# Attention scores from one product with Wq Wk^T instead of separate q and k products, in a four-stage hybrid block

## The chip, the core and the metric

The kernel runs on one core of a Trainium2 chip. The metric is the device time of one execution in microseconds (us), the median of several runs. Five engines work from their own in-order queues and meet only at semaphores: TensorE (PE in the profile, its weight loads PEld), VectorE (DVE), ScalarE (ACT), GpSimd (POOL) and SyncE (SP), which here only issues DMAs.

## The reference

Four stages work on x of shape (2, 2048, 256), fp32: a banded attention, a mixture of 8 experts, a linear attention, and the same mixture again. Each is added to x and takes the layer norm of x as input. Only the first is touched:

```python
qkv = x @ W_qkv + b_qkv                      # x: the normalised rows, C = 256
q, k, v = jnp.split(qkv, 3, axis=-1)
scores = jnp.einsum('bid,bjd->bij', q, k) / np.sqrt(C * ATTN_SPAN)
scores = scores * _band_mask(T, ATTN_SPAN, x.dtype)   # j in (i - 64, i]; no softmax
out = jnp.einsum('bij,bjd->bid', scores, v)
return _layer_norm(out, ln_w, ln_b)
```

## The kernel before

The 4096 rows are cut into 8 groups (G) of 4 tiles (GT) of 128 rows. x stays in on-chip memory for the whole attention. Products that must be accurate are made from rounded parts: an operand is split into a high part (fp32r) and the rest, and `multiply` (lines 244 to 254) adds hi*hi, hi*lo and lo*hi, so one product with 256 summed rows is 6 matmuls. The scores and the product with v are plain fp32 matmuls.

For group g, in the order of each engine:

- **TensorE** (`project`, line 741): q and k as four chunks of 128 columns, each 6 matmuls of 512 moving columns, in two banks in turn (banks 2 and 3); then v for four row tiles, each 6 matmuls of 256 columns, two tiles to a bank (banks 4 and 5). Then `turn(g+1)` transposes the normalised rows of the next group into banks 2 and 3; then `scores` and `values` of group g-1, tile by tile, with `turn_1(g-3)` and `logits(g-3)`, which prepare the gate of the next stage, among and behind them.
- **VectorE**: statistics of x for group g+2, `keep_logits(g-4)`, statistics of the attention output of g-2, the variances, `front(g+1)` (the normalised rows), `out_rows(g-2)` (line 536), `shift_of_residual`, `take_v(g)` (line 554: v from the bank, plus bias), `masked(g-1, 0)` and `(g-1, 1)` (line 570: the score times the mask), `left(g+1)` (line 563: the low part of the rows), `masked(g-1, 2)` and `(g-1, 3)`, statistics of the residual.
- **ScalarE**: `take_q_k(g)` (line 406), `normalise_1(g-3)`, `copy_rows(g+1)` (line 398: the high part of the rows), half an expert's weights rounded (line 418), the attention outputs taken (line 425), the turned rows (line 448), the other half of the weights.
- **GpSimd**: the bias of the layer norm added to x, the low parts of two weight pieces, the inverse root (`pow`, line 689) that `out_rows` waits for, and the residual.

Everything is written out by hand: nothing plans the order. Two waits matter. `project` may write a bank of v only when `take_v` has read what stood there; before, both halves wait for reads of the group before:

```python
for h in range(2):
    if g >= 1:
        pe.wait_ge(s_vs, 2 * g + h - 1)
```

And `out_rows(g-2)` on VectorE, which stands ahead of `take_v(g)`, waits for GpSimd's root:

```python
if g >= 2:
    dve.wait_ge(s_rsq, g + 3)
    out_rows(g - 2)
```

Of the kernel before, what the change touches and what calls it, by code (L numbers as in the profile page):

```python
# [22 lines left out]
P = 128  # L23
# [4 lines left out]
GT = 4  # L28
# [20 lines left out]
VW = P + 2  # L49
RSQRT_MAGIC = 0x5F3759DF  # L50
# [57 lines left out]
def program(nc, x, w_qkv, bqkv_cols, b_qkv, ln_w, ln_b, wq_t, bq_cols, wk_t, b_k, wv_t, b_v, wo_t, b_o,  # L108
            wg, bg, w1, b1, w2, b2, consts, out):
    with ExitStack() as ctx:  # L110
        _program(nc, ctx, x, w_qkv, bqkv_cols, b_qkv, ln_w, ln_b, wq_t, bq_cols, wk_t, b_k, wv_t, b_v, wo_t, b_o,
                 wg, bg, w1, b1, w2, b2, consts, out)


def _program(nc, ctx, x, w_qkv, bqkv_cols, b_qkv, ln_w, ln_b, wq_t, bq_cols, wk_t, b_k, wv_t, b_v, wo_t, b_o,
# [18 lines left out]
    with ExitStack() as shared:  # L134
        a_w = [sb(f"a_w_{part}", [P, KC, 3 * D], F32R, c=shared) for part in ("hi", "lo")]
        a_xn = [sb(f"a_xn_{part}", [P, KC, GN], F32R, c=shared) for part in ("hi", "lo")]
        k_t = sb("k_t", [P, 3, KC, GN], c=shared)
# [119 lines left out]
    def attention(logit):  # L257
        G = GROUPS
        with ExitStack() as c:
# [19 lines left out]
            zeros = sb("zeros", [P, ROW], c=c)  # L279
# [27 lines left out]
            s_whi, s_wlo = sem("a_w_hi_ready"), sem("a_w_lo_ready")  # L307
            s_xt, s_xhi, s_xlo = sem("a_xt_psum"), sem("a_xn_hi_ready"), sem("a_xn_lo_ready")
# [19 lines left out]
            def _(sp):  # L328
# [5 lines left out]
                sp.dma_start(w_sb[:, :, :], w_qkv.rearrange("(c p) n -> p c n", p=P)).then_inc(s_w, 16)  # L334
# [55 lines left out]
            def _(act):  # L390
                act.dma_start(bqk[:, :], bqkv_cols[:, 0:2 * KC]).then_inc(s_b, 16)
                act.dma_start(bv_sb[:, :], b_qkv[2 * D:3 * D].partition_broadcast(P)).then_inc(s_b, 16)
# [13 lines left out]
                def take_q_k(g):  # L406
# [43 lines left out]
                act.wait_ge(s_w, 16)  # L450
                act.activation(w_hi[:, :, 0:2 * D], w_sb[:, :, 0:2 * D], ACT.Copy).then_inc(s_whi, 1)
                act.activation(w_hi[:, :, 2 * D:3 * D], w_sb[:, :, 2 * D:3 * D], ACT.Copy).then_inc(s_whi, 1)
                copy_rows(0)
                act.wait_ge(s_b, 16 * 6)
                for g in range(G):
                    take_q_k(g)
# [6 lines left out]
                    round_weights(g, 0)  # L463
                    if g >= 1:
# [20 lines left out]
            def _(dve):  # L485
# [4 lines left out]
                dve.memset(zeros[:, :], 0.0).then_inc(s_zero, 1)  # L490

# [62 lines left out]
                def take_v(g):  # L554
# [3 lines left out]
                    for h in range(2):  # L558
                        dve.wait_ge(s_v, 2 * g + h + 1)
# [1308 lines left out]
```

## Time and profile before

| | |
|---|---|
| median of 3 runs | 976.86 us (976.23 to 979.25) |
| the profiled execution, its own time | 972.14 us |
| its span, first to last instruction | 970.4 us |
| TensorE busy over the span | 850.3 us (88%) |
| VectorE, GpSimd, ScalarE busy | 567.2, 529.9, 437.8 us |
| mean granted TensorE clock | 0.932 |

The attention is the first 184 us of the span, the first mixture ends at about 466 us, and the linear attention lies between there and 674 us. In the rows below, times are microseconds from the start of the span; a row of the timeline that stands for several instructions is marked x2 or x4, and its duration goes from the start of the first to the end of the last. A matmul's record is longer than its share of TensorE, since matmuls are pipelined, so the time of a series is read from start to start. The clock is given as a share of 2.4 GHz: 1.00 is 2.4 GHz and 0.50 is 1.2 GHz.

### The profile page before, as it was taken

Reading aid. Unit: us, or ns where it says so; the run is one execution under the profiler, and the core shown is the slowest. Engines: PE = TensorE matmul, PEld = TensorE weight load, DVE = VectorE, ACT = ScalarE, POOL = GpSimd, SP = SyncE. Lnnn points to the kernel's source line nnn. Section 1 sums busy time; section 2 is a strip of 40 time slices with the busy share of each in tenths; the row PEclk is TensorE's granted clock in tenths of the full one; section 3 lists DMA queues with packets and bytes.
Section 4 is the critical chain, followed back from the end, with each engine's and each line's share of the span. In section 5 each row is a group of like instructions: output and inputs, shape, how many; then the busy total and the mean of one; then the engine's idle time right before and its main releaser. Section 6 shows DMA issues by size and latency. Waiting matters only on the chain. (4 is left out here: it accounts for less than half of the span.)

```text
span 970.4 us, 19874 instructions
## 1 busy us (share of the span) xinstructions
PE 850.3 (88%) x5560; PEld 762.1 (79%) x5560; DVE 567.2 (58%) x1436; ACT 437.8 (45%) x875; POOL 529.9 (55%) x364
## 2 busy tenths in 40 slices
PE   5999998549999999999169998996289999999994
PEld 4899997438999999999147778996279999999993
DVE  6676655665555555555156665773845555555552
ACT  2455553325555555555123332444245555555552
POOL 3488674025787777786212230110057787777863
PEclk9999999569999999999669999996689999999997
DMA  9655456753444444444351004433734544444442
GB/s 308 236 175 174 152 191 225 288 194 64 75 79 79 79 78 79 75 82 60 56 162 42 1 1 187 139 105 137 263 73 73 84 78 78 71 79 77 79 70 35
DMA packets 80770, 111.11 MB, mean 115 GB/s; under 512 B 15200, under 2 KB 67040, under 8 KB 80160
## 3 DMA queue, kind: packets, MB, share of 16 engines
q0 software_dynamic: 27264, 37.82, 24.1%
q1 hardware_dynamic: 42528, 69.93, 20.5%
q10 hardware_dynamic: 10880, 2.11, 1.2%
q8 instruction: 54, 0.88, 0.4%
q14 instruction: 44, 0.36, 0.1%
HBM read 62.62 MB, written 47.22 MB: 113 GB/s over the span
## 5 line engine op out<-in xcount | busy, mean ns | idle before, releaser
L1117 POOL DMA_INDIRECT m_xg<-row_table,m_idx x142 | 157.0, 1106 | 128.0 <-POOLq L896 76.3
L1225 DVE TENSOR_TENSOR m_ht_lo<-m_ht,m_ht_hi 128x512 fp32r<-128x512 f32 x142 | 98.4, 693 | 147.0 <-ACT m_ht L1175 147.0
L1174 ACT ACTIVATE m_ht_hi<-bank 128x512 fp32r<-128x512 f32 x142 | 85.0, 599 | 207.2 <-PE bank L1276 207.2
L1124 POOL DMA_INDIRECT out_x<-m_y_sc,m_idx x71 | 116.8, 1645 | 41.6 <-SPq L1147 22.6
L1124 POOL DMA_INDIRECT sum<-m_y_sc,m_idx x71 | 114.4, 1611 | 41.6 <-SPq L1147 20.7
L247 PE MATMUL bank<-w_hi,m_xt_hi 128*128 x284 | 102.4, 442 | 1.1 <-ACT m_xt_hi L1161 1.1
L247 PE MATMUL bank<-w_hi,m_ht_hi 128*128 x568 | 101.9, 301 | 1.5 <-ACT m_ht_hi L1174 1.5
L1209 DVE TENSOR_TENSOR m_h<-bank,m_b 128x512 f32<-128x512 f32 x142 | 97.0, 683 | 5.6 <-PE bank L252 5.5
L1219 DVE TENSOR_TENSOR m_y<-bank,m_b 128x256 f32<-128x256 f32 x142 | 60.3, 424 | 58.9 <-PE bank L252 57.5
L252 PE MATMUL bank<-w_hi,m_ht_lo 128*128 x568 | 90.5, 281 | 0.0
L252 PE MATMUL bank<-w_hi,m_xt_lo 128*128 x284 | 90.2, 399 | 0.0
L249 PE MATMUL bank<-m_w_lo,m_ht_hi 128*128 x568 | 89.9, 280 | 0.0
L249 PE MATMUL bank<-w_lo,m_xt_hi 128*128 x284 | 89.7, 397 | 0.0
L1276 PE MATMUL bank<-cst,m_h 128*128 128x128 f32 x568 | 86.1, 274 | 0.9 <-DVE m_h L1209 0.9
L1175 ACT ACTIVATE m_ht<-bank 128x512 f32<-128x512 f32 x142 | 84.2, 593 | 0.0
L247 PEld LDWEIGHTS bank<-w_hi,m_ht_hi 128*128 128x128 f32 x568 | 76.5, 190 | 2.1 <-issue 1.9
L252 PEld LDWEIGHTS bank<-w_hi,m_ht_lo 128*128 128x128 f32 x568 | 76.8, 188 | 0.3
L249 PEld LDWEIGHTS bank<-m_w_lo,m_ht_hi 128*128 128x128 f32 x568 | 76.9, 188 | 0.0
L1182 ACT ACTIVATE m_y_sc<-m_y,m_xg 128x256 f32<-128x256 f32 x142 | 72.5, 510 | 3.8 <-DVE m_y L1219 3.8
L1161 ACT ACTIVATE m_xt_hi<-bank 128x256 fp32r<-128x256 f32 x142 | 54.7, 385 | 42.7 <-PE bank L1240 24.0
L1276 PEld LDWEIGHTS bank<-cst,m_h 128*128 128x128 f32 x568 | 65.8, 141 | 2.3 <-DVE m_h L1209 1.9
L1240 PE MATMUL bank<-cst,m_xg 128*128 128x128 f32 x284 | 55.2, 276 | 11.1 <-DMA m_xg<-row_table,m_idx 11.1
(199 smaller groups left out, 1624.3 us busy)
## 6 DMA issues: line engine op xcount, KB each, us to landing
a_stage<-in_w SPq DMA_DIRECT2D x16, 512.0 KB, 4.2
w_low<-a_stage SPq DMA_DIRECT2D x16, 512.0 KB, 2.9
m_w_lo<-w_low SPq DMA_DIRECT2D x4, 2048.0 KB, 15.1
w_lo<-w_low SPq DMA_DIRECT2D x2, 2560.0 KB, 10.1
a_x_sb<-in_x SPq DMA_DIRECT2D x8, 512.0 KB, 9.4
sum<-a_x_sb SPq DMA_DIRECT2D x8, 512.0 KB, 2.9
row_table<-a_rows_sb SPq DMA_DIRECT2D x8, 512.0 KB, 3.7
m_b<-in_b SPq DMA_DIRECT2D x2, 2048.0 KB, 7.5
```

What stands on the lines that cost most here:

```text
L247: pe.matmul(to, hi(k), w_hi(k), start=(k == 0), stop=False)
L249: pe.matmul(to, hi(k), w_lo(k), start=False, stop=False)
L252: mm = pe.matmul(to, lo(k), w_hi(k), start=False, stop=(k == chunks - 1))
L1117: pool.indirect_dma_start(xg[s % RING][:, :], None, table, bass.IndirectOffsetOnAxis(idx[:, s:s + 1], 0)).then_inc(s_g[s % RING], 16)
L1124: pool.indirect_dma_start(total, bass.IndirectOffsetOnAxis(idx[:, s:s + 1], 0), y_sc[s % RING][:, :], None, compute_op=ALU.add).then_inc(s ...
L1174: act.activation(ht_hi[:, :, :], in_bank, ACT.Gelu).then_inc(f_ghi, 1)
L1175: act.activation(ht[:, :, :], in_bank, ACT.Gelu).then_inc(f_gelu, 1)
L1182: act.activation(y_sc[q][:, :], y_sb[:, :], ACT.Copy, scale=xg[q][:, ds(e + D, 1)]).then_inc(f_ys, 1)
L1209: dve.tensor_tensor(h_sb[:, :], bank[1][:, :], b1_sb[:, ds(now, 1), :].rearrange("p a n -> p (a n)"), ALU.add).then_inc(f_hb, 1)
L1219: dve.tensor_tensor(y_sb[:, :], bank[3][:, 0:D], b2_sb[:, ds(before, 1), :].rearrange("p a n -> p (a n)"), ALU.add).then_inc(f_yb, 1)
L1225: dve.tensor_tensor(ht_lo[:, :, :], ht[:, :, :], ht_hi[:, :, :].bitcast(F32), ALU.subtract).then_inc(f_glo, 1)
L1276: mm = pe.transpose(bank[2][:, k * P:(k + 1) * P], h_sb[:, k * P:(k + 1) * P], ident)
```

## The change

The scores are rewritten. With A = Wq Wk^T, q k^T is x A x^T plus terms with the biases. The kernel makes A once, on TensorE, from the transposed weights. In `project` one product A^T x plus a constant vector (`c_sb`) takes the place of q and k; its result is used where k stood, and the normalised rows in full fp32 (`xn_t`, a third copy beside the high and the low part) are used where q stood. The remaining bias term, one number for each key, is made as column 256 of v, whose product is now 258 columns wide, and is added to the score by the instruction that masks it.

- v's four tiles now have a bank each in turn, bank 4, 5, 4, 5, and `take_v` reads them one by one.
- ScalarE gets `keep_rows(g+1)`, two copies of 512 columns, which must be done before `project(g+1)` and before `turn_1(g-3)`.
- `masked` is two instructions for each tile, where it was one for three tiles of four.
- At the start TensorE makes A (4 fp32 matmuls of 256 columns) and 10 products of one column for the vectors before it turns the first rows. 512 KB of transposed q and k weights and 256 KB of v weights are loaded where 768 KB came in one transfer.

```diff
+            xn_t = sb("xn_t", [P, 3, KC, GN], c=c)
+            v_sb = sb("v_sb", [P, 3, GT, VE], c=c)          # VE = D + 2
...
-                def take_q_k(g):
+                def take_k(g):
                     if g >= 2:
                         act.wait_ge(s_s, GT * (g - 1))
-                    for m in range(2 * KC):
-                        act.wait_ge(s_qk, 2 * KC * g + m + 1)
-                        to = q_t[:, g % 2, m, :] if m < KC else k_t[:, g % 3, m - KC, :]
-                        act.activation(to, bank[2 + m % 2][:, :], ACT.Identity, bias=bqk[:, m:m + 1]).then_inc(s_qks, 1)
+                    for m in range(KC):
+                        act.wait_ge(s_qk, KC * g + m + 1)
+                        act.activation(k_t[:, g % 3, m, :], bank[2 + m][:, :], ACT.Identity, bias=c_sb[:, m:m + 1]).then_inc(s_qks, 1)
+
+                def keep_rows(g):
+                    if g >= 3:
+                        act.wait_ge(s_s, GT * (g - 2))
+                    for k in range(KC):
+                        act.wait_ge(s_xlo, KC * g + k + 1)
+                        act.activation(xn_t[:, g % 3, k, :], bank[2 + k][:, :], ACT.Copy).then_inc(s_xt32, 1)
...
                     if g < G - 1:
                         copy_rows(g + 1)
                     round_weights(g, 0)
+                    if g < G - 1:
+                        keep_rows(g + 1)
                     if g >= 1:
                         take_out(g - 1, 0)
...
                 def take_v(g):
-                    for h in range(2):
-                        dve.wait_ge(s_v, 2 * g + h + 1)
-                        dve.tensor_tensor(v_sb[:, g % 3, 2 * h:2 * h + 2, :], bank[4 + h][:, :]...
+                    for t in range(GT):
+                        dve.wait_ge(s_v, GT * g + t + 1)
+                        dve.tensor_tensor(v_sb[:, g % 3, t, :], bank[4 + t % 2][:, 0:VE], bv_sb[:, :], ALU.add).then_inc(s_vs, 1)
...
                 def masked(g, t):
-                        dve.tensor_tensor(sc[:, t % 2, 0:P + SPAN], bank[t % 2][:, 0:P + SPAN],
-                                          cst[:, at:at + P + SPAN], ALU.mult).then_inc(s_ss, 2)
+                    dve.scalar_tensor_tensor(sc[:, t % 2, 0:P], bank[t % 2][:, 0:P], v_sb[:, g % 3, t, D:D + 1], const("mask_own"),
+                                             ALU.add, ALU.mult).then_inc(s_ss, 1)
+                    dve.scalar_tensor_tensor(sc[:, t % 2, P:P + SPAN], bank[t % 2][:, P:P + SPAN], v_sb[:, pb, tb, D:D + 1],
+                                             cst[:, at:at + SPAN], ALU.add, ALU.mult).then_inc(s_ss, 1)
...
                 def project(g):
-                    for m in range(2 * KC):
-                        if m >= 2:
-                            pe.wait_ge(s_qks, 2 * KC * g + m - 1)
+                    pe.wait_ge(s_xt32, KC * (g + 1))
+                    for m in range(KC):
                         cols = slice(m * P, (m + 1) * P)
-                        multiply(pe, bank[2 + m % 2][:, :], lambda k: w_hi[:, k, cols], lambda k: w_lo[:, k, cols],
+                        multiply(pe, bank[2 + m][:, :], lambda k: wa_hi[:, k, cols], lambda k: wa_lo[:, k, cols],
                                  lambda k: xn_hi[:, k, :], lambda k: xn_lo[:, k, :], KC, nothing, s_qk)
-                    for h in range(2):
-                        if g >= 1:
-                            pe.wait_ge(s_vs, 2 * g + h - 1)
-                        for t in (2 * h, 2 * h + 1):
+                    for t in range(GT):
+                        if GT * g + t >= 2:
+                            pe.wait_ge(s_vs, GT * g + t - 1)
+                        rows_t = slice(t * P, (t + 1) * P)
+                        multiply(pe, bank[4 + t % 2][:, 0:VE], lambda k: xn_hi[:, k, rows_t], lambda k: xn_lo[:, k, rows_t],
+                                 lambda k: wv_hi[:, k, :], lambda k: wv_lo[:, k, :], KC, nothing, s_v)
...
+                for k in range(KC):
+                    for f in range(KC):
+                        mm = pe.matmul(bank[0][:, k * D:(k + 1) * D], wqk_t[:, KC + f, k * P:(k + 1) * P], wqk_t[:, f, :],
+                                       start=(f == 0), stop=(f == KC - 1))
+                mm.then_inc(s_alg, 1)
```

TensorE, `project` of group 1 from the last chunk of k on, before (a_qk and a_v are the semaphores that `take_q_k` and `take_v` raise; a_w is the weights, a_xn the rows):

```order
L247 MATMUL bank<-a_xn_hi,a_w_hi 128x512 [waits a_qk]
L247 MATMUL bank<-a_xn_hi,a_w_hi 128x512
L249 MATMUL bank<-a_xn_lo,a_w_hi 128x512 x2
L252 MATMUL bank<-a_xn_hi,a_w_lo 128x512 x2
L247 MATMUL bank<-a_w_hi,a_xn_hi 128x256 [waits a_v]
L247 MATMUL bank<-a_w_hi,a_xn_hi 128x256
L249 MATMUL bank<-a_w_lo,a_xn_hi 128x256 x2
L252 MATMUL bank<-a_w_hi,a_xn_lo 128x256 x2
L247 MATMUL bank<-a_w_hi,a_xn_hi 128x256 x2
L249 MATMUL bank<-a_w_lo,a_xn_hi 128x256 x2
L252 MATMUL bank<-a_w_hi,a_xn_lo 128x256 x2
L247 MATMUL bank<-a_w_hi,a_xn_hi 128x256 [waits a_v]
```

and the same group of the changed kernel, from its first tile of v on:

```order
L250 MATMUL bank<-a_wv_hi,a_xn_hi 128x258 [waits a_v]
L250 MATMUL bank<-a_wv_hi,a_xn_hi 128x258
L252 MATMUL bank<-a_wv_lo,a_xn_hi 128x258 x2
L255 MATMUL bank<-a_wv_hi,a_xn_lo 128x258 x2
L250 MATMUL bank<-a_wv_hi,a_xn_hi 128x258 [waits a_v]
L250 MATMUL bank<-a_wv_hi,a_xn_hi 128x258
L252 MATMUL bank<-a_wv_lo,a_xn_hi 128x258 x2
L255 MATMUL bank<-a_wv_hi,a_xn_lo 128x258 x2
L250 MATMUL bank<-a_wv_hi,a_xn_hi 128x258 [waits a_v]
L250 MATMUL bank<-a_wv_hi,a_xn_hi 128x258
L252 MATMUL bank<-a_wv_lo,a_xn_hi 128x258 x2
L255 MATMUL bank<-a_wv_hi,a_xn_lo 128x258 x2
```

The wait on `take_v` stood twice in a group, ahead of tiles 0 and 2, and stands now ahead of each tile; the ones ahead of tiles 2 and 3 name reads of the same group.

VectorE, group 4 from the output rows on, before:

```order
L536 TENSOR_SCALAR n_sb<-o_sb,a_mean_var,a_rsqrt 128x256 [waits a_residual,a_rsqrts_ready]
L536 TENSOR_SCALAR n_sb<-o_sb,a_mean_var,a_rsqrt 128x256 x3
L528 SCALAR_TENSOR_TENSOR a_shift<-a_mean_var,a_rsqrt 128x4
L560 TENSOR_TENSOR v_sb<-bank,bv_sb 128x512 [waits a_v_psum,a_out_psum]
L560 TENSOR_TENSOR v_sb<-bank,bv_sb 128x512 [waits a_v_psum]
L578 TENSOR_TENSOR sc<-bank,cst 128x128 [waits a_scores_psum]
L581 TENSOR_TENSOR sc<-bank,cst 128x64
L575 TENSOR_TENSOR sc<-bank,cst 128x192 [waits a_scores_psum]
```

and in the changed kernel:

```order
L562 TENSOR_SCALAR n_sb<-o_sb,a_mean_var,a_rsqrt 128x256 [waits a_residual,a_rsqrts_ready]
L562 TENSOR_SCALAR n_sb<-o_sb,a_mean_var,a_rsqrt 128x256 x3
L554 SCALAR_TENSOR_TENSOR a_shift<-a_mean_var,a_rsqrt 128x4
L586 TENSOR_TENSOR v_sb<-bank,bv_sb 128x258 [waits a_v_psum,a_out_psum]
L586 TENSOR_TENSOR v_sb<-bank,bv_sb 128x258 [waits a_v_psum] x3
L602 SCALAR_TENSOR_TENSOR sc<-bank,v_sb,cst 128x128 [waits a_v,a_scores_psum]
L604 SCALAR_TENSOR_TENSOR sc<-bank,v_sb,cst 128x64
L602 SCALAR_TENSOR_TENSOR sc<-bank,v_sb,cst 128x128 [waits a_scores_psum]
L604 SCALAR_TENSOR_TENSOR sc<-bank,v_sb,cst 128x64
```

The place of `take_v` has not moved: it still stands behind the output rows, which wait for GpSimd's root (a_rsqrts_ready).

TensorE at the start of the changed kernel, where row 5 here is the first that the kernel before had (the transposes of the first rows):

```order
L860 MATMUL bank<-a_rows_sb 128x256 [waits a_weights,a_q_k_biases,a_zeroed,a_identity]
L860 MATMUL bank<-a_rows_sb 128x256 x3
L866 MATMUL bank<-bqk,a_rows_sb 128x1 x8
L869 MATMUL bank<-bqk 128x1 x2
L233 MATMUL bank<-cst,a_rows_sb 128x128 [waits a_rows]
L233 MATMUL bank<-cst,a_rows_sb 128x128 x7
L250 MATMUL bank<-a_xn_hi,a_wa_hi 128x512 [waits a_xn_lo_ready,a_xn_hi_ready,a_xn_t_ready,a_small_weights,a_w_lo_ready]
```

Fourteen products now stand ahead of the first transposes, and the first product of `project` waits for the third copy of the rows as well (a_xn_t_ready).

## Rows read from the trace of the kernel before

**Rows 1.** Stretches: length, PE, PEld, DVE, ACT, POOL busy, clock, DMA share, GB/s.
```profile
14.01:24.53 10.52, 10.52 (x49) 8.98 (x50) 7.70 (x24) 2.76 (x4) 7.01 (x4) 1.00 1.09 353
27.66:37.68 10.02, 10.02 (x48) 8.59 (x49) 6.51 (x14) 3.67 (x5) 8.28 (x4) 0.83 0.93 339
45.40:53.94 8.54, 8.54 (x50) 7.53 (x49) 7.42 (x24) 4.09 (x6) 5.14 (x3) 1.00 0.38 125
61.66:70.18 8.52, 8.52 (x50) 7.54 (x49) 7.25 (x33) 4.36 (x7) 5.92 (x4) 1.00 0.55 191
118.50:126.94 8.44, 8.44 (x50) 7.46 (x50) 5.76 (x24) 4.72 (x8) 6.53 (x3) 1.00 0.59 182
137.43:145.87 8.44, 8.44 (x51) 7.46 (x51) 4.46 (x20) 4.75 (x9) 6.24 (x3) 1.00 0.56 184
```

**Rows 2.** Timeline of PE, group 5: start, duration, engine, line, instruction, operands.
```profile
99.58 0.71 PE L247 MATMUL bank<-a_xn_hi,a_w_hi 128*128 128x512 f32 x2
105.15 0.40 PE L247 MATMUL bank<-a_w_hi,a_xn_hi 128*128 128x256 f32 x2
108.02 1.03 PE L230 MATMUL bank<-cst,a_rows_sb 128*128 128x128 f32 x8
```

**Rows 3.** Timeline of DVE, group 5; in brackets the idle time before and its releaser.
```profile
99.77 0.19 DVE L603 TENSOR_TENSOR logit<-bank,bg_sb 128x32 f32<-128x32 f32 x1 [0.42 <-PE bank L827]
104.98 1.38 DVE L536 TENSOR_SCALAR n_sb<-o_sb,a_mean_var,a_rsqrt 128x256 f32<-128x256 f32 x4 [1.20 <-POOL a_rsqrt L689]
106.28 0.16 DVE L528 SCALAR_TENSOR_TENSOR a_shift<-a_mean_var,a_rsqrt 128x4 f32<-128x4 f32 x1
```

**Rows 4.** Timeline of POOL, group 1 and group 5.
```profile
27.70 4.73 POOL L711 TENSOR_TENSOR a_stage<-a_stage,w_hi 128x1024 fp32r<-128x1024 f32 x2 [4.07 <-ACT w_hi L418]
...
102.56 2.38 POOL L689 TENSOR_TENSOR a_rsqrt<-a_var_eps,a_minus_half 128x12 f32<-128x12 f32 x1 [0.61 <-DVE a_var_eps L516]
106.44 2.39 POOL L700 TENSOR_TENSOR n_sb<-n_sb,lw 128x1024 f32<-128x1024 f32 x1 [1.50 <-DVE n_sb L536]
```

**Rows 5.** Timeline of DVE: last work ahead of taking v, groups 0, 1, 2, 3, 6, 7.
```profile
19.79 1.37 DVE L523 TENSOR_SCALAR a_rows_sb<-a_x_sb,a_mean_var,a_rsqrt 128x256 f32<-128x256 f32 x4
30.04 3.51 DVE L523 TENSOR_SCALAR a_rows_sb<-a_x_sb,a_mean_var,a_rsqrt 128x256 f32<-128x256 f32 x4
51.48 1.39 DVE L536 TENSOR_SCALAR n_sb<-o_sb,a_mean_var,a_rsqrt 128x256 f32<-128x256 f32 x4 [0.58 <-POOL a_rsqrt L689]
69.67 0.15 DVE L528 SCALAR_TENSOR_TENSOR a_shift<-a_mean_var,a_rsqrt 128x4 f32<-128x4 f32 x1
124.31 0.15 DVE L528 SCALAR_TENSOR_TENSOR a_shift<-a_mean_var,a_rsqrt 128x4 f32<-128x4 f32 x1
143.47 0.16 DVE L528 SCALAR_TENSOR_TENSOR a_shift<-a_mean_var,a_rsqrt 128x4 f32<-128x4 f32 x1
```

**Rows 6.** Page, part 5: a group of 256 columns read from a bank.
```profile
L1219 DVE TENSOR_TENSOR m_y<-bank,m_b 128x256 f32<-128x256 f32 x142 | 60.3, 424 | 58.9 <-PE bank L252 57.5
```

**Rows 7.** Start of the program: timelines of ACT, PE and DVE, in order of time.
```profile
9.41 1.06 ACT L451 ACTIVATE a_w_hi<-a_rows_sb 128x1024 fp32r<-128x1024 f32 x1 [3.79 <-DMA a_rows_sb<-in_w_qkv]
9.97 1.94 PE L230 MATMUL bank<-cst,a_rows_sb 128*128 128x128 f32 x8 [9.97 <-DVE a_rows_sb L523]
12.58 1.29 DVE L567 TENSOR_TENSOR a_xn_lo<-bank,a_xn_hi 128x512 fp32r<-128x512 f32 x2 [0.85 <-ACT a_xn_hi L404]
25.60 1.08 ACT L404 ACTIVATE a_xn_hi<-bank 128x512 fp32r<-128x512 f32 x2 [3.06 <-PE bank L230]
26.57 2.01 ACT L418 ACTIVATE w_hi<-a_stage 128x1024 fp32r<-128x1024 f32 x2
```

**Rows 8.** Linear attention: PE's idle time before 595.48, and three stretches.
```profile
595.48 1.97 PE L230 MATMUL bank<-cst,b_rows_sb 128*128 128x128 f32 x8 [2.63 <-DVE b_rows_sb L1593]
...
595.00:596.00 1.00, 0.52 (x3) 0.53 (x4) 0.42 (x2) 0.00 (x0) 0.00 (x0) 0.67 1.01 414
598.00:599.00 1.00, 1.00 (x7) 1.00 (x7) 0.23 (x1) 0.62 (x2) 0.00 (x0) 0.62 1.03 414
507.00:508.00 1.00, 0.00 (x0) 0.00 (x0) 0.12 (x1) 1.00 (x3) 0.00 (x0) 1.00 0.00 0
```

More of the change, by code:

```diff
@@ L49 @@
 VW = P + 2
+VE = D + 2
 RSQRT_MAGIC = 0x5F3759DF
@@ L134, in _program @@
     with ExitStack() as shared:
-        a_w = [sb(f"a_w_{part}", [P, KC, 3 * D], F32R, c=shared) for part in ("hi", "lo")]
+        a_wa = [sb(f"a_wa_{part}", [P, KC, D], F32R, c=shared) for part in ("hi", "lo")]
+        a_wv = [sb(f"a_wv_{part}", [P, KC, D + 16], F32R, c=shared)[:, :, 0:VE] for part in ("hi", "lo")]
         a_xn = [sb(f"a_xn_{part}", [P, KC, GN], F32R, c=shared) for part in ("hi", "lo")]
+        sb("a_spacer", [P, EARLY * KC * HID - 2 * KC * (GN + 2 * D + 16)], c=shared)
         k_t = sb("k_t", [P, 3, KC, GN], c=shared)
@@ L785, in values @@
                     pb, tb = before(g, t)
-                    pe.matmul(bank[6 + t % 2][:, 0:D], sc[:, t % 2, 0:P], v_sb[:, g % 3, t, :], start=True, stop=False)
-                    pe.matmul(bank[6 + t % 2][:, 0:D], sc[:, t % 2, P:2 * P], v_sb[:, pb, tb, :],
+                    pe.matmul(bank[6 + t % 2][:, 0:D], sc[:, t % 2, 0:P], v_sb[:, g % 3, t, 0:D], start=True, stop=False)
+                    pe.matmul(bank[6 + t % 2][:, 0:D], sc[:, t % 2, P:2 * P], v_sb[:, pb, tb, 0:D],
                               start=False, stop=True).then_inc(s_o, 1)
@@ L810, in turn_1 @@
                     pe.wait_ge(s_xhi, KC * (last + 1))
+                    pe.wait_ge(s_xt32, KC * (last + 1))
                     if g >= 1:
@@ L829, in logits @@
                     mm.then_inc(s_lg, 1)
+                pe.wait_ge(s_w, 16)
+                pe.wait_ge(s_bqk, 16)
+                for k in range(KC):
+                    for f in range(KC):
+                        mm = pe.matmul(bank[0][:, k * D:(k + 1) * D], wqk_t[:, KC + f, k * P:(k + 1) * P], wqk_t[:, f, :],
+                                       start=(f == 0), stop=(f == KC - 1))
+                mm.then_inc(s_alg, 1)
+                for at, of, col in [(k, 0, KC) for k in range(KC)] + [(KC + k, KC, 0) for k in range(KC)]:
+                    a = at % KC * P
+                    for f in range(KC):
+                        pe.matmul(bank[1][:, at:at + 1], wqk_t[:, of + f, a:a + P], bqk[:, col + f:col + f + 1],
+                                  start=(f == 0), stop=(f == KC - 1))
+                for f in range(KC):
+                    mm = pe.matmul(bank[1][:, 2 * KC:2 * KC + 1], bqk[:, f:f + 1].to_broadcast([P, P]), bqk[:, KC + f:KC + f + 1],
+                                   start=(f == 0), stop=(f == KC - 1))
+                mm.then_inc(s_alg, 1)
                 turn(0)
                 pe.wait_ge(s_wlo, 1)
-                pe.wait_ge(s_b, 16 * 6)
+                pe.wait_ge(s_b, 16 * 5)
                 for g in range(G):
```

97 lines of the change are left out of this document (51 added, 46 removed).

## The prediction

> **What bounds the kernel now.** I read the page first, then the stretches of the attention by group, then the timelines of the four engines over one group, and last the clock. In the attention TensorE is the bound: from the start of `project` to the start of the next transposes it is busy for the whole stretch, at full clock, 8.54 us in group 2 and 8.44 in groups 6 and 7, 10.52 and 10.02 in groups 0 and 1 where the clock is low for a part [rows 1]. Group 5 splits as follows [rows 2]: q and k are 24 matmuls from 99.58 to 105.15, 0.232 us each; v is 24 matmuls to 108.02, 0.120 us each.
>
> The second thing to see is how late VectorE is. In group 5 it is free for `take_v` at 106.28 + 0.16 less the 0.08 by which the next instruction starts inside the record of the one before (106.28 against 104.98 + 1.38), so at 106.36, which is 6.78 us after `project` began [rows 3]. What stands ahead is a chain: logits of the group before, released by TensorE at the end of its round, then statistics, GpSimd's root (2.38 us [rows 4]), the output rows, the shift. Now TensorE needs nothing of `take_v` in the same group, so that lateness costs nothing.
>
> **The change part by part.**
>
> *TensorE's work.* Twelve of the 24 matmuls of 512 columns go: 12 x 0.232 = 2.78 us a group, 22.2 us in eight groups. v's matmuls grow from 256 to 258 columns: by the slope between the two kinds (0.112 us for 256 columns) 0.001 us each, nothing. The nearest rows bound one of them between 0.120 and 0.232 us [rows 2]; I take 0.120, the size it almost has.
>
> *The wait that comes in.* v has one tile to a bank in two banks, so tile 2 waits until tile 0 of the same group has been read. Without a wait TensorE would be there at 2.78 + 1.44 = 4.2 us after the start of `project`. VectorE is there at D, then reads 258 columns (0.42 us, as 256 columns of [rows 6]) and hands over (0.14 us, as from the end of the low rows, 12.58 + 1.29 = 13.87, to `project` at 14.01 [rows 7, 1]). Tiles 2 and 3 take 1.44 us; tile 3's wait is over by then. So the next transposes start at D + 2.0. Queued behind the wait are the transposes, the scores and all that ends in the logits, which release VectorE's next chain: the two engines now wait for each other in turn, and the 2.78 us saved lie inside the stall. D stays as it is, since its chain starts with those logits (or with the masked scores, in groups 1 to 3) at the same distance from `project`.
>
> D from the last work ahead of `take_v` [rows 5, 3] less the start of `project` [rows 1, 2], always less the 0.08, and D + 2.0 against the stretch before:
>
> - group 2: 52.79 - 45.40 = 7.4, 9.4 against 8.54, +0.9
> - group 3: 69.74 - 61.66 = 8.1, 10.1 against 8.52, +1.6
> - groups 4 and 5: 6.8, 8.8 against 8.44, +0.3 each
> - group 6: 124.38 - 118.50 = 5.9, 7.9 against 8.44, -0.5
> - group 7: 143.55 - 137.43 = 6.1, 8.1 against 8.44, -0.3
>
> Together +2.3 us, where TensorE's work alone would have given -16.7.
>
> *Groups 0 and 1.* Group 1: D = 33.47 - 27.66 = 5.8, so 7.8 against 10.02, -2.2; part of that is low clock that now falls on half as many matmuls. Group 0: D was 21.08 - 14.01 = 7.1, now 6.0, because `project` starts 1.1 us later against VectorE's queue (next item): 8.0 against 10.52, -2.5.
>
> *The start.* Before, q/k/v weights (768 KB) had landed by 9.41 and the first transposes ran from 9.97, eight in 1.94 us, 0.24 each at the low clock; the low rows ended 13.87 [rows 7]. Now the 512 KB that make A come first. Two thirds of 9.41 is 6.3, but x comes ahead of both, so I estimate 8.0, between 6.3 and 9.4. Four fp32 products of 256 columns at twice 0.24 make 1.9 us, ten small ones at 0.24 make 2.4, so the transposes end at 8.0 + 4.3 + 1.9 = 14.2. Copies and low rows follow as before, 1.96 us, then the second of the copies of `keep_rows`, 0.6, and the handoff: `project` starts at 16.9 against 14.01, +2.9. With the weights there at 6.3 it is +1.2, at 9.4 it is +4.3.
>
> *`keep_rows`.* Two copies of 512 columns, 1.08 us [rows 7]. Before group 1 nothing covers them: copy of the high rows until 26.7, half of the weights until 27.6, then 1.1 us, so `project` starts at about 28.8 against 27.66, +1.2 (0 to 1.6). From group 2 on scores and values lie between; there I put 0.1 us a group for `turn_1`, which now waits for them, and for the masks in two instructions, +0.7 in all. The copies that go from ScalarE (two of q) are about as long as those that come.
>
> Sum before the clock: +2.3 - 2.2 - 2.5 + 2.9 + 1.2 + 0.7 = +2.4 us.
>
> *The clock.* TensorE's stalls would be D + 0.56 less 4.2: 3.8, 4.5, 3.2, 3.2, 2.3 and 2.5 us in groups 2 to 7. The trace has such gaps. After 2.1 us without matmuls (transposes end about 25.6, `project` at 27.66) the clock fell to 1.2 GHz within the next stretch, whose mean of 0.83 over 10.02 us is 3.4 us low [rows 7, 1]. After 2.63 us it fell near 595.3 and came back near 598.8 [rows 8]. But around 507 to 508 TensorE stood still and the clock stayed at 2.4 GHz [rows 8]. Each fall is 3.4 us at half speed, 1.7 us lost, and it lies on transposes and scores, which nothing covers. Six stalls, two of them longer than any of the gaps just named: I take four falls, +6.8 us (none: 0; all: +10.2).
>
> Sum: +9.2 us on the profiled execution's own 972.14, of which 970.4 is the span: 981.3. The median of the runs shown is 4.7 above that execution, so 976.86 + 9.2 = 986.
>
> **A rule that speaks against it.** In group 1 four rows of `front` took 3.51 us where four take 1.37, and they ran while GpSimd had two subtractions of 2.4 us under way until 32.43: VectorE stood behind GpSimd [rows 5, 4]. The masks read a bank and one table now; in the change they read a bank, a table and a column of v_sb. The Trainium skill, "SBUF — State Buffer", section "SBUF: two separate sides", says that a VectorE instruction with two inputs in SBUF cannot share the port pair with a GpSimd instruction that reads SBUF: the later one waits for the whole of the other. By that rule the third rival below would be the likely case, if the column counts as an input; no row here shows that form beside a busy GpSimd.
>
> **The rivals.**
>
> *TensorE's saving arrives.* If VectorE were at `take_v` by 4.2 us, the groups 2 to 7 would give -16.7 instead of +2.3, and the clock would stay: 976.9 - 16.7 - 2.2 - 2.5 + 4.8 = 960. For it: VectorE waited 0.42 us for TensorE at the head of its chain. Against: that is all its slack, and six times D is 5.9 or more. Half of it, by a VectorE chain that moves up because TensorE reaches the scores earlier, would be 970. 0.08 for both.
>
> *The wait comes in, but the clock holds*: +2.4, 979.3. The gap at 507 speaks for it, the two falls against. It would take at most one fall in six stalls. 0.18.
>
> *GpSimd stops the masks.* In group 5 GpSimd is busy from 106.44 without a gap with operations of 2.4 us, four in a row [rows 4]; the first mask comes about 11 us into the group. If masks and GpSimd took turns, three of the first four would wait up to 2.4 us, some 5 us a group, +30 in six to seven groups on top of 986: 1016. It decides from the first mask that begins behind GpSimd's. Against: one of the three inputs is in PSUM, and a value per row is no stream. 0.10.
>
> *258 columns cost as much as 512*: 12 x 0.11 = 1.3 us behind each stall, +10: 996. 0.04.
>
> **How the numbers follow.** The forecast has 0.60: two to six falls, 982 to 992. A measurement of this kernel tells about 0.3% from no change, 2.9 us, so 973.9 to 979.8 is the same. Faster: 0.08, the first rival. Same: most of the second and a little of the forecast's lower end, 0.17. Slower: 0.75. The range of 8 in 10 leaves out the first rival below and the last two above: 975 to 995.
>
> **What would show it.** A wait of TensorE ended by VectorE's read of v (L586) in groups 2 to 7, 2 to 4.5 us each, some 19 us in all, would show the wait; `project` to transposes at 8 to 10 us as listed, D unchanged. TensorE's busy time in the attention falls by some 20 us less what low clock adds. The first `project` at about 17. Means of the clock below 1.00 in most groups from 2 on. Wrong if those waits are under 1 us (then D moved up), if the masks have durations over 1 us, or if v's matmuls stand more than 0.13 us apart.

## The result, and the profile after

The changed kernel takes 991.46 us (median of 3 runs, 987.57 to 997.99) against 976.86: 1.62% slower, ratio 1.0162, 95% interval 1.013 to 1.0194. Run again beside the experiments below it was 992.67 us (6 runs), ratio 1.0179 (1.0145 to 1.0213). The profiled execution has 987.57 us as its own time, 15.4 above that of the kernel before (972.14).

The head of the page of the changed kernel (span, busy time of each engine, granted clock in 40 slices):

```profile
span 985.8 us, 19782 instructions
PE 848.1 (86%) x5492; PEld 760.3 (77%) x5492; DVE 574.1 (58%) x1482; ACT 435.3 (44%) x875; POOL 528.7 (54%) x364
PEclk8988999657999999999869999997579999999997
```

TensorE has less to do and the kernel is longer. The view that says why is the list of TensorE's waits up to 205 us, which holds the whole attention (line waited at, what ended the wait, us in total, times, longest; four of its lines):

```profile
PE bank L250 <- DVE v_sb L586: 17.9, 8, 4.0
PE bank L860 <- DMA a_rows_sb<-in_w_qk_t: 9.2, 1, 9.2
PE bank L250 <- ACT xn_t L430: 6.0, 2, 3.2
PE bank L810 <- DVE sc L604: 0.7, 2, 0.5
```

The first line did not exist before: 17.9 us of waiting for VectorE's read of v, one wait in each of the eight groups, of which those of groups 0 and 1 are 0.4 and 0.8 us and the other six 1.8 to 4.0. The table has one row for each of the groups 0 to 7, from the start of `project` to the next transposes; columns: stretch, length, busy time of the engines, granted clock of TensorE, share of the DMA engines, GB/s. It answers to [rows 1] and, for group 5, [rows 2]:

```profile
19.05:27.52 8.47, 8.07 (x36) 6.81 (x37) 7.49 (x25) 1.38 (x2) 6.47 (x4) 0.73 1.10 350
31.75:38.50 6.75, 5.97 (x37) 5.26 (x38) 5.85 (x13) 2.18 (x3) 6.71 (x4) 1.00 0.72 249
46.21:56.62 10.41, 7.08 (x39) 6.37 (x38) 7.91 (x26) 2.71 (x4) 6.88 (x4) 0.89 0.48 149
64.88:76.18 11.30, 7.28 (x38) 6.55 (x37) 7.99 (x35) 4.79 (x8) 7.76 (x4) 0.79 0.46 158
87.72:97.46 9.74, 6.93 (x39) 6.23 (x38) 6.42 (x30) 3.46 (x6) 7.50 (x4) 0.89 0.49 162
108.72:118.70 9.98, 7.19 (x38) 6.47 (x38) 6.42 (x30) 3.46 (x6) 7.75 (x4) 0.85 0.48 160
129.59:138.46 8.87, 6.95 (x38) 6.25 (x38) 6.17 (x26) 3.46 (x6) 6.88 (x4) 0.87 0.55 178
149.70:163.48 13.78, 11.96 (x70) 11.00 (x70) 6.93 (x29) 4.79 (x8) 11.06 (x5) 0.88 0.57 191
```

(In group 7 scores come ahead of the next transposes, so its row is longer; to its first scores it takes 8.42 us, against 8.44 before.) In groups 2 to 6 a stretch is 8.9 to 11.3 us long with about 7 us of work in it, where before it was 8.4 to 8.5 and full [rows 1]. One stall from close by, group 4, TensorE's timeline (start, us, line, operation; idle time before it in brackets):

```profile
91.75 0.40 PE L255 MATMUL bank<-a_wv_hi,a_xn_lo 128*128 128x258 f32 x2
94.96 0.56 PE L250 MATMUL bank<-a_wv_hi,a_xn_hi 128*128 128x258 f32 x2 [2.81 <-DVE v_sb L586]
95.31 0.63 PE L252 MATMUL bank<-a_wv_lo,a_xn_hi 128*128 128x258 f32 x2
97.46 1.64 PE L233 MATMUL bank<-cst,a_rows_sb 128*128 128x128 f32 x8
```

and VectorE's, the same group, with GpSimd's row that lies beside the masks:

```profile
93.12 1.38 DVE L562 TENSOR_SCALAR n_sb<-o_sb,a_mean_var,a_rsqrt 128x256 f32<-128x256 f32 x4 [1.20 <-POOL a_rsqrt L717]
94.41 0.15 DVE L554 SCALAR_TENSOR_TENSOR a_shift<-a_mean_var,a_rsqrt 128x4 f32<-128x4 f32 x1
94.48 0.75 DVE L586 TENSOR_TENSOR v_sb<-bank,bv_sb 128x258 f32<-128x258 f32 x2
99.98 0.35 DVE L602 SCALAR_TENSOR_TENSOR sc<-bank,v_sb,cst 128x128 f32<-128x128 f32 x1 [1.85 <-PE bank L799]
...
99.41 2.37 POOL L723 TENSOR_TENSOR a_x_sb<-a_x_sb,lb 128x1024 f32<-128x1024 f32 x1
```

TensorE has the first two tiles of v ready at about 92.1 and stands until VectorE comes to them at 94.48, 6.76 us after the project's start at 87.72. This time from the start of `project` to VectorE's first read of v is the prediction's D, and it is what it was before [rows 3]. Behind the stall the same matmuls are slower: from pair to pair of 258 columns it is 0.43 us (95.31 to 95.74) instead of 0.24, and the record of the eight transposes is 1.64 us long instead of 1.04. The clock in stretches of 1 us around the stall of group 2 shows it:

```profile
53.00:54.00 1.00, 0.00 (x0) 0.00 (x0) 1.00 (x5) 0.00 (x0) 0.25 (x1) 1.00 0.95 322
54.00:55.00 1.00, 0.94 (x5) 0.94 (x6) 0.34 (x2) 0.00 (x0) 1.00 (x1) 0.66 0.91 237
57.00:58.00 1.00, 1.00 (x8) 1.00 (x7) 0.28 (x1) 0.00 (x0) 1.00 (x1) 0.64 0.00 0
58.00:59.00 1.00, 1.00 (x11) 1.00 (x10) 0.00 (x0) 0.76 (x2) 1.00 (x2) 1.00 0.00 0
```

TensorE is idle from 50.7 to 54.06, the clock falls to 1.2 GHz at about 54.3 and is back at 2.4 GHz at about 57.7: 3.4 us low, as the prediction had it, but this happens at each of the six stalls of groups 2 to 7 (1.8 to 4.0 us long), with the same 3.4 us in five of them. In group 3, the longest stall, the clock falls at about 71.4, inside the stall, and is low for 6.8 us; in the second execution of the kernel (changed_again) group 3 is low for 3.4 us too.

The start, TensorE's timeline, to be read beside [rows 7]:

```profile
9.22 3.75 PE L860 MATMUL bank<-a_rows_sb 128*128 128x256 f32 x8 [9.22 <-DMA a_rows_sb<-in_w_qk_t]
12.76 2.13 PE L866 MATMUL bank<-bqk,a_rows_sb 128*128 128x1 f32 x16
15.20 1.07 PE L233 MATMUL bank<-cst,a_rows_sb 128*128 128x128 f32 x8
19.05 1.19 PE L250 MATMUL bank<-a_xn_hi,a_wa_hi 128*128 128x512 f32 x2 [2.78 <-ACT xn_t L430]
```

`project` starts at 19.05 against 14.01. Where the 15.4 us are, then, in the profiled execution against that of before: start +5.0; groups 0 and 1 with what lies between them -2.1 -3.3 +1.1; stretches of groups 2 to 7 +7.9; the stretches between them +4.5 (low clock, and 0.15 us a group ahead of the residual transposes); from the last scores to the last logits +0.6; after the attention +1.6.

### The profile page after: what moved, and what is told of

Same layout as the page of the kernel before. It is cut to its first block and busy times, and to the rows that moved or that the text cites. A ratio compares the mean times of both kernels' runs of the same rounds, so it can differ in the third digit from the quotient of the medians.

```text
span 985.8 us, 19782 instructions
## 1 busy us (share of the span) xinstructions
PE 848.1 (86%) x5492; PEld 760.3 (77%) x5492; DVE 574.1 (58%) x1482; ACT 435.3 (44%) x875; POOL 528.7 (54%) x364
## 5 line engine op out<-in xcount | busy, mean ns | idle before, releaser
L1158 POOL DMA_INDIRECT m_xg<-row_table,m_idx x142 | 159.5, 1124 | 129.0 <-POOLq L937 76.4
L1165 POOL DMA_INDIRECT out_x<-m_y_sc,m_idx x71 | 113.3, 1596 | 42.1 <-SPq L1188 22.0
L1237 DVE TENSOR_TENSOR m_xt_lo<-bank,m_xt_hi 128x256 fp32r<-128x256 f32 x142 | 58.9, 415 | 10.3 <-ACT m_xt_hi L1202 10.2
## 6 DMA issues: line engine op xcount, KB each, us to landing
m_w_lo<-w_low SPq DMA_DIRECT2D x4, 2048.0 KB, 15.5
```

The lines of the kernel that those rows point to most:

```text
L1158: pool.indirect_dma_start(xg[s % RING][:, :], None, table, bass.IndirectOffsetOnAxis(idx[:, s:s + 1], 0)).then_inc(s_g[s % RING], 16)
L1165: pool.indirect_dma_start(total, bass.IndirectOffsetOnAxis(idx[:, s:s + 1], 0), y_sc[s % RING][:, :], None, compute_op=ALU.add).then_inc(s ...
```

## The experiments

A yardstick first. All that stands behind the attention (the two mixtures of experts and the linear attention) has the same code in all kernels here, yet from the first mixture's first transposes to the end it took between 754.9 and 763.0 us over the thirteen profiled executions. So beside each time stands M, the start of these transposes: 214.32 us before, 228.11 and 228.08 in two executions of the changed kernel. M and the ratios agree on which side of the kernel before a run lies. M comes from one execution of each kernel and moves by chance as well: with the start of the changed kernel, the first `project` came at 19.05 to 19.63 us in five executions and at 22.0 and 22.2 in two, and group 1's stretch in the changed code was 6.75 or 8.4 us long by the clock. So the steadiest measure, given where it matters, is the time from the project of group 2 to that of group 7: 92.03 us before, 103.49 and 103.10 in the two executions of the changed kernel. Ratios are against the kernel before on the same chip.

### The changed kernel again

> The changed kernel as it is, beside the kernel before on the chip of these runs, as the measure for the edits above: 1.013 to 1.019 of before by its first runs. Theory (six stalls with a fall of the clock each): 17 to 19 us of TensorE's wait for v up to 205 us, and a project-to-transposes stretch of 8.4 to 11.3 us in groups 2 to 7 again. Rival (the profiled run was a mild one, since two runs were 4 and 10 us longer): waits of over 20 us.

Measured: 1.0179, M 228.08, waits for v 18.1 us in eight times. The stretches of groups 2 to 6 are 10.59, 10.41, 9.48, 9.91 and 8.70 us (57.08 - 46.49 and so on). The profiled run was no exception.

### The clock held over the stall

```
+ if t == 2 and g >= 2:
+     for i in range((25, 31, 21, 21, 13, 12)[g - 2]):
+         pe.matmul(bank[i % 2][:, D:2 * D], xn_hi[:, 0, 0:P], wa_hi[:, 0, :], ...)
  if GT * g + t >= 2:
      pe.wait_ge(s_vs, GT * g + t - 1)
```

> The changed kernel with 123 spare products of 256 columns, whose results nobody reads, ahead of v tile 2 in groups 2 to 7 (25, 31, 21, 21, 13, 12), so that TensorE works through most of the stall; the wait stays. Theory (each stall also costs a stretch at the lower clock, 1.7 us a group): the clock stays at full rate in these groups, and the time falls by 8 to 10 us to 981 to 984 us. Rival (the clock would be low there anyway, or the loss is the wait alone): 990 to 992 us.

Measured: 978.7 us, 1.0063 (1.0042 to 1.0084), M 220.47, so 7.6 us less of M, although its group 1 happened to run at the low clock (8.40 us against 6.75). The whole is 1.1% shorter by the two ratios, some 11 us, of which the attention accounts for these 7.6. Two stretches (groups 3 and 4) and the stall's place in group 4:

```profile
65.51:75.61 10.10, 9.76 (x69) 9.05 (x68) 8.00 (x35) 4.54 (x8) 6.70 (x3) 1.00 0.54 192
86.17:94.95 8.78, 8.48 (x59) 7.79 (x59) 6.42 (x30) 3.27 (x6) 6.66 (x3) 1.00 0.55 169
...
90.44 2.67 PE L784 MATMUL bank<-a_wa_hi,a_xn_hi 128*128 128x256 f32 x21
93.41 0.51 PE L250 MATMUL bank<-a_wv_hi,a_xn_hi 128*128 128x258 f32 x2 [0.30 <-DVE v_sb L586]
```

The clock is 1.00 in groups 2 to 7. VectorE comes to v as late as ever, only the wait is filled with products that nobody reads. Adding 123 products makes the kernel shorter: from the project of group 2 to that of group 7 it is 95.25 us against 103.49, 1.65 us a group, which is the price of a fall (3.4 us at half speed; 2.2 us in group 3, 1.4 to 1.6 in the others). The stretches without the clock are 9.39, 10.10, 8.78, 8.80 and 7.90 us: against before +0.85, +1.58, +0.35, +0.36 and -0.54, where the prediction's list says +0.9, +1.6, +0.3, +0.3 and -0.5. Wait and clock are thereby measured apart.

### The wait alone, in the kernel before

```
- multiply(pe, bank[4 + h][:, (t % 2) * D:(t % 2 + 1) * D], ...)     # two tiles to a bank
+ if GT * g + t >= 2:
+     pe.wait_ge(s_vs, GT * g + t - 1)
+ multiply(pe, bank[4 + t % 2][:, 0:D], ...)                         # one tile to a bank
```

`take_v` reads the four tiles one by one, as in the changed kernel.

> The kernel before with each v tile in a bank of its own, two banks, so that tile 2 waits for the read of tile 0 of its group as in the changed kernel; q, k and their products stay. Theory (the wait costs because the products removed uncover it): TensorE is at tile 2 at 7.0 us after the project's start and VectorE has read tile 0 at 7.2 to 8.6; stalls of 0.4 to 1.6 us in groups 2 to 5, 3.5 us in all, 978 to 982 us. Rival (the wait costs whatever stands ahead of it, 2.8 us a group and the clock): 990 to 1000 us. Rival 2 (no stall at all): 977 us.

Measured: 979.25 us, 1.006 (1.0039 to 1.0081), M 218.37. TensorE's wait for v:

```profile
PE bank L247 <- DVE v_sb L560: 2.2, 3, 1.3
```

against 17.9 in the changed kernel. The clock stays at 1.00 in groups 2 to 7 here, the stall of 1.3 us in group 3 included:

```profile
71.17 0.50 PE L247 MATMUL bank<-a_w_hi,a_xn_hi 128*128 128x256 f32 x2 [1.32 <-DVE v_sb L560]
```

So the same wait, on the same D, costs 4 us of M while q and k stand ahead of it. From project 2 to project 7 this kernel takes 95.42 us, and filled, which has twelve products fewer in each group and the same clock, 95.25: while the wait stands, the twelve products are worth nothing, because VectorE sets the length of the group. Their absence then uncovers a stall that is long enough for the clock to fall, and that is the rest of the loss in these groups. The stretches of groups 2 to 6 are 3.4 us longer in all (9.39, 10.10, 8.95, 8.77, 8.56), somewhat more than the listed waits, since the first matmuls behind a wait take longer too (0.50 us a pair instead of 0.40).

### The wait taken away: v in four banks

```
+ def v_room(t): return bank[(4, 5, 7, 6)[t]][:, 0:VE]
- if GT * g + t >= 2: pe.wait_ge(s_vs, GT * g + t - 1)
+ if g >= 1: pe.wait_ge(s_vs, GT * (g - 1) + t + 1)
+ (tile 2 waits for the outputs, tile 3 for the logits that these banks held)
```

> The changed kernel with v tiles 2 and 3 in banks 7 and 6, so that no tile of v waits for a read of its own group; VectorE's order stays. Theory (the new wait and the clock it drops carry the loss): the 17.9 us of TensorE's wait for v in the attention go, but VectorE still reads v at the same time (6.8 us after the project's start), so part comes back as a wait of values for the masks, about 1.5 us a group, 9 us in all; 975 to 982 us against 991.5 for the changed kernel. Rival (the loss is the dearer start and the added copies, the wait only takes up time that would be idle anyway): 989 to 992 us.

Measured: 969.09 us, 0.9945 (0.9924 to 0.9966), M 207.34: faster than both kernels, and better than expected. TensorE's waits in the attention:

```profile
PE bank L250 <- ACT xn_t L434: 6.0, 2, 3.2
PE bank L818 <- DVE sc L608: 3.5, 6, 1.6
PE bank L233 <- ACT xn_t L434: 1.5, 3, 0.5
```

The 17.9 us of v are gone and 3.5 came back at the masks, where 9 were expected; that the scores cover more of VectorE's lateness than was assumed is the likely reason, and no run tests it. From the project of group 2 to that of group 7: 84.91 us, with the clock at 1.00.

### The wait made short: VectorE reads v sooner

```
+ take_v(g, 0, 2)
  if g >= 2:
      dve.wait_ge(s_rsq, g + 3)
      out_rows(g - 2)
  if g >= 3:
      shift_of_residual()
- take_v(g)
+ take_v(g, 2, GT)
```

> The changed kernel with VectorE taking v tiles 0 and 1 ahead of its wait for the root of the outputs' variance, where it idles 1.2 us, and tiles 2 and 3 where it took all four. Theory (TensorE waits because VectorE reads v late): the wait shrinks from 17.9 us to under 3, the clock stays up in groups 2 to 7, which gives back another 8 to 10 us; 962 to 970 us, faster than both kernels. Rival 1 (another engine sets the group's length, ScalarE or GpSimd or VectorE's own queue): the wait moves to the next project or to values, 980 to 990 us. Rival 2 (dearer start and copies carry the loss): 989 to 992 us.

Measured: 969.31 us, 0.9953 (0.9932 to 0.9974), M 209.95. VectorE in group 4 (project started at 83.78):

```profile
86.60 1.38 DVE L549 TENSOR_SCALAR a_rows_sb<-a_x_sb,a_mean_var,a_rsqrt 128x256 f32<-128x256 f32 x4
87.90 0.76 DVE L586 TENSOR_TENSOR v_sb<-bank,bv_sb 128x258 f32<-128x258 f32 x2
89.19 1.38 DVE L562 TENSOR_SCALAR n_sb<-o_sb,a_mean_var,a_rsqrt 128x256 f32<-128x256 f32 x4 [0.53 <-POOL a_rsqrt L718]
```

The two reads lie in the time in which VectorE waited for GpSimd's root; the output rows start 5.41 us after the project, as in the changed kernel (93.12 - 87.72 = 5.40). The edit costs nothing and TensorE's wait for v falls to 4.1 us, with the clock at 1.00 in groups 2 to 7 and 85.21 us from project 2 to project 7. This and the run before are two independent ways to undo the one step that the forecast blamed, and both give 2.2 to 2.3% back.

### Both together

> own_room and take_early together: v tiles in four banks, tiles 0 and 1 read early. Theory (the two take away different waits: take_early leaves 4.1 us of waiting for v, own_room 3.5 us for the masks): both go, 3 to 4 us less than either, 0.991 of before. Rival (what is left of the wait only moves to the next one, rows' copies or logits): same as either, 0.994 to 0.995.

Measured: 964.99 us, 0.9897 (0.9852 to 0.9941), M 206.84. The time is the theory's number, but the attention says otherwise: M is only 0.5 us under own_room's, and from the project of group 2 to that of group 7 it takes 85.18 us against 84.91. There the rival was right. In the profiled execution the lower time is from the part behind the attention, 754.9 us against 761.8, which the edit doesn't touch; whether it is so in the other three is not shown. What ended last in place of the two waits is in the next run's theory.

### The second copy of the rows taken off the path

```
- multiply(pe, bank[2 + m][:, :], ...)                    # A product
+ multiply(pe, bank[m][:, :], ...)
- transpose_rows(pe, rows1, g % 2, bank[2:4], s_tt)       # residual rows
+ transpose_rows(pe, rows1, g % 2, bank[4:6], s_tt)
(the waits of the other engines follow these banks)
```

> rooms_early with the A product written to banks 0 and 1 and the transposes of the residual rows to banks 4 and 5, so that neither waits for ScalarE's second copy of the rows (keep_rows). Theory (keep_rows stands on the path: 1.1 us ahead of each of the first two projects, 0.5 us ahead of the residual transposes in groups 3 to 5): 3 to 4 us less than rooms_early. Rival (the copy is hidden; VectorE's rounding left-over ends last anyway): within 0.5 us of rooms_early.

Measured: 963.23 us, 0.9872 (0.9831 to 0.9913), M 201.78, 5.1 us less than rooms_early. Its start happened to be 2.7 us later (22.00 against 19.27) and its group 1 to run at full clock (5.97 us against 8.39), which all but cancel. The wait ahead of the project of group 1, in rooms_early and in this kernel:

```profile
31.04 1.19 PE L250 MATMUL bank<-a_xn_hi,a_wa_hi 128*128 128x512 f32 x2 [3.18 <-ACT xn_t L434]
```

```profile
32.41 0.70 PE L250 MATMUL bank<-a_xn_hi,a_wa_hi 128*128 128x512 f32 x2 [2.10 <-DVE a_xn_lo L596]
```

From the transposes to the project 4.22 and 3.13 us: `keep_rows` costs 1.1 us there, as the prediction had it (+1.2). In the later groups the residual transposes no longer wait for it either: 81.09 us from project 2 to project 7, 4.1 less than rooms_early. That is 2.2 us a group less than before (92.03) of the 2.78 that the twelve products are worth.

### The start

Three runs. turn_first is take_early with the transposes of group 0 ahead of the products for A:

> take_early with the transposes of group 0 and their three copies ahead of the products that build A and the two columns, which then run beside the copies. Theory (the start is dearer because these products stand in a row between the weights' landing and the first transposes): the first project starts 1.5 to 2 us sooner for the same clock, and the time is 1 to 2 us under take_early's (0.9953 of before). Rival (the start's extra is the weights' later landing and the clock): within 0.5 us of take_early.

Measured: 970.68 us, 0.9936 (0.9913 to 0.9959), M 209.85, as take_early's 209.95: the rival's number, but neither cause. `project` starts at 17.61, sooner as the theory said, and then:

```profile
26.65 0.80 PE L250 MATMUL bank<-a_wv_hi,a_xn_hi 128*128 128x258 f32 x2 [4.62 <-DVE v_sb L586]
```

VectorE's chain for group 1 stands ahead of its reads of v, so a sooner project only waits longer: project 0 is 4.5 us sooner than take_early's 22.16, project 1 1.2 us sooner, and project 2 not at all (49.99 against 49.96). A gain at one wait of the start is lost at the next, here also because group 1 ran longer at the low clock (8.59 us against 7.38).

all_warm is own_banks with this order and with spare products meant to raise the clock:

> own_banks with turn_first's order of the start, and 24 spare products of zeros on TensorE while it waits for the first load. Theory (the products that build A run at the lower clock, 3.5 us of them and the ten columns 2.1 to 2.9): the first project starts at 14 to 15.5 us against 19 to 22 in the runs so far, 4 to 6 us less than own_banks, 0.983 to 0.986 of before. Rival (their pace is set by something else than the clock, so spare work changes nothing): 1.5 us less than own_banks, from the order alone.

Measured: 960.83 us, 0.9839 (0.9804 to 0.9873), the lowest time of all, but M 201.99 is own_banks' 201.78 and the first project came at 19.54, not at 14 to 15.5: missed. TensorE's timeline:

```profile
6.40 7.87 PE L765 MATMUL bank<-k_t 128*128 128x128 f32 x48 [6.40 <-DMA cst<-in_consts]
14.10 1.04 PE L233 MATMUL bank<-cst,a_rows_sb 128*128 128x128 f32 x8
14.98 1.89 PE L871 MATMUL bank<-a_rows_sb 128*128 128x256 f32 x8
16.71 1.84 PE L877 MATMUL bank<-bqk,a_rows_sb 128*128 128x1 f32 x16
```

The spare products stood behind TensorE's wait for the identity, began at 6.40 and took until the transposes of group 0, which start at 14.10 where turn_first had them at 9.90: they held them up. But they settle the price: from the first product of A to the next kind it is 1.73 us (16.71 - 14.98), against 3.54 in the changed kernel (12.76 - 9.22) and 3.41 in turn_first (15.05 - 11.64). That the slower pace is the lower clock has to be worked out, since the clock column reads 1.00 at the start of every one of these kernels. The first matmuls of 512 columns in group 0 follow each other at 0.43 us before and in the changed kernel; in the changed kernel the column reads 0.50 there (20 to 23 us), and before it reads 1.00 [rows 1]. So at the start a 1.00 in the column says nothing, and the pace does. The Trainium skill, "FP8 and Floating Point Precision", section "TensorE Precision Notes", says that true FP32 makes four passes through the array; four passes of 256 columns at 2.4 GHz would be an estimated 0.43 us a product, and the trace agrees: 1.73 us for four is 0.43 each.

start_order moves group 1's measuring on VectorE ahead as well, and start_warm puts 32 spare products at the very beginning:

> own_banks with turn_first's order of the start, and VectorE measuring group 1's rows ahead of its work on the weights of the scores. Theory (the start is dearer by the weights' products, but what ends last by the transposes of group 1 is VectorE's chain for group 1, so both must move): group 1's transposes start at 24 to 26 us against 26.8 to 29.3 in own_room, rooms_early and own_banks; 2 to 4 us less than own_banks (0.9872 of before), 0.983 to 0.985. Rival (the transfer of group 1's rows ends last): group 1's transposes stay at 27 us or later, 0.986 to 0.988.

> start_order with 32 spare products of zeros on TensorE from the start of the program, ahead of its wait for the identity. Theory (the weights' products take 3.5 us at the lower clock and 1.9 at full clock): they take 1.9 us, the first project starts 2 us sooner than in start_order, and as group 1's chain on VectorE lies beside it, 0 to 2 us less. Rival (the spare products end late and hold up the first transposes, or the clock has fallen again): the same as start_order or up to 2 us more.

Measured: start_order 963.96 us, 0.9878 (0.9847 to 0.9909), M 200.56; group 1's transposes start at 25.63 as the theory said, but the time is own_banks', not 2 to 4 us less: between the transposes of group 2 and its project lie 8.64 us (36.05 to 44.69) instead of 7.77 (38.38 to 46.15), so part is lost at the next wait again. Another 1.3 us is lost in group 1, which ran partly at the low clock (7.28 us against 5.97), and M is 1.2 us lower. start_warm 965.26 us (957.87 to 971.31), 0.9898 (0.9858 to 0.9938), M 199.28: products of A in 1.89 us again, first project 0.8 us sooner than in start_order, not 2. Its times scatter over 13 us, and the granted clock goes with them: 0.929 over the span of the fastest execution, 0.919 over that of the slowest. So a start with the weights' products in a better place takes 0 to 2.5 us off M, against a kernel whose own start came late by chance, and nothing that the times can show.

What beats both kernels, with its interval clear of 1: own_room, take_early and all that build on them. The best of them lie between 0.984 and 0.990 of before, and their intervals overlap.

## Why the prediction was right, and where its steps were not

The forecast (slower, 986 us, 975 to 995) held: 991.46 is in the range. By its steps:

- **The wait**: right in place and size. Stalls were listed from 2.3 to 4.5 us in groups 2 to 7; they were 3.33, 4.02, 2.81, 2.79, 1.93 and 1.82, since the last matmul ahead of the stall ends 4.4 to 4.5 us after the project's start rather than 4.2, and reading and handing over take 0.48 us rather than 0.56. The lengthening without the clock matches within 0.1 us a group in groups 2 to 6 (run filled). D stayed within 0.1 us in these groups; in group 7 it was 5.8 us instead of 6.1.
- **The clock**: the price of one fall (1.7 us) was right, measured 1.65. The count was the step that failed: I took four falls, there were six, +3.4 us of the miss. The gaps that the prediction named had told both ways: behind 2.1 us (group 1) and 2.63 us [rows 8] the clock fell, behind 2.3 us (to 508.32, where [rows 8] has the clock at 1.00) it did not, and I took the middle.
- **The start**: +5.0 against +2.9, outside the +4.3 that I gave as its end. Two terms were mis-sized. The weights landed at 9.2 to 10.2 in these runs, not at 8.0: from issue to landing 512 KB took 7.2 us, where 768 KB had taken 7.6; why so little less is not shown. And the four fp32 products took 3.54 us (9.22 to 12.76), not 1.9, because I priced them as twice a transpose at the low clock; about that (1.73) is what they take at full clock. The small ones took 2.4 as said.
- **Groups 0 and 1**: -2.1 against -2.5, and -3.3 against -2.2. Group 1 ran at full clock through its 6.75 us after an idle time of 3.19 us; in filled, whose code is the same up to there, it ran at 0.66 and took 8.40 us. So 1.7 us of that term is chance, and here it was luck. The prediction also says that the clock was low for a part of group 0 before; that is right by the pace of the matmuls (0.43 us apart up to 18.4), though its row in [rows 1] reads 1.00.
- **`keep_rows`**: +1.1 against +1.2 at group 1, and about 0.15 us a group later; with the stall gone it and the banks that it holds cost 0.8 us a group (81.09 against 85.18 us from project 2 to project 7), a cost that the stall covered.
- **After the attention**: 1.6 us more, which no step had. Against a scatter of 8 us in that part it is nothing to explain.
- **Together**: the profiled execution was forecast at 981.3 and took 987.57, 6.3 us more: start +2.1, groups 0 and 1 with what lies between them -0.7, groups 2 to 7 with their clock +3.2 (the fifth and sixth fall +3.4), after the attention +1.6. The misses were smaller than the range allowed for, and the luck in group 1 hid 1.7 us more.
- **The rivals**: the saving did not arrive as the kernel stands. With VectorE at v 4.1 us after the project's start (take_early, 87.90 - 83.78) half of it does: 85.21 against 92.03 us from project 2 to project 7, 1.4 of 2.78 us a group, and 969 us where the rival had 960. So its condition was the right one and its size was not. The clock did not hold. 258 columns cost what 256 do (0.12 us apart). GpSimd did not stop the masks: at 99.98 a mask of 128 columns takes 0.35 us while GpSimd is in an operation from 99.41 to 101.78, with two inputs in SBUF; three more masks fall into the same operation, each as short. By the rule of "SBUF — State Buffer" in the Trainium skill, "SBUF: two separate sides", that mask would have had to wait for GpSimd if its column of v_sb counted as an input from SBUF; the trace shows that a value per row doesn't count as one.

## What to carry to other kernels

Work removed from the engine that is the bound is only worth what the next wait behind it allows: before counting a saving, find the earliest time at which the other engines can deliver what that engine will then wait for, and look for the place in their order where they idle. A buffer that goes from two tiles to one tile a bank adds such a wait within the same group, and here it cost the whole saving; moving two reads in VectorE's order, or two other banks, gave 2.2 to 2.3% back. Price a clock fall at each new stall of TensorE of the size of these six, and give the chance that it stays away as a chance: behind 1.3 us here, and in some places behind 2.3 and 3.2 us, it did.

## What the runs showed of the hardware

- Each of six stalls of 1.8 to 4.0 us went with a fall to 1.2 GHz, for 3.4 us in five of them and 6.8 us in the longest, in two executions alike but for the longest (3.4 us in the second); spare products over the stall kept 2.4 GHz and took 1.65 us a group off the attention. In before_wait a stall of 1.3 us left the clock up, and after 3.2 us of idle time in group 1 it stayed up in two executions of the changed kernel and was low in own_room and filled.
- An fp32 product of 256 columns takes 0.43 us with TensorE kept busy ahead of it and 0.89 without ((12.76 - 9.22) / 4), half the pace, against 0.12 for one of v's in the rounded form. The ten products of one column took 2.4 us here (12.76 to 15.20) and 4.1 in take_early (13.36 to 17.49), where the pace is the lower one all through.
- The clock column read 1.00 from the start of the program on until the first change that it shows, also where the matmuls ran at half pace: 14.01 to 18.4 us before, 22.16 to 24.9 in take_early.
- The same code behind the attention took 754.9 to 763.0 us in thirteen executions, a scatter that hides edits of 1 to 3 us. The granted clock goes with a part of it: of 27 executions of the kernel before on one chip the fastest (970.49 us) has 0.930 over the span and one of the slowest (976.61) 0.926. In the thirteen traces it does not explain all, since that part took 758.4 us in all_warm with TensorE busy for 683.2 and 763.0 in turn_first with 682.1.
